# Rank loop of a mixture-of-experts dispatch: the one-hot times the row number on ACT instead of POOL

**Profiler page.** One profiled execution on the slowest core, in us unless ns is written; L12 is line 12 of the kernel. 1 busy time (PEld: TensorE's weight loads), 2 busy tenths in 40 slices (PEclk: granted clock), 3 DMA queues, 4 the chain that ended last, 5 costly groups with the idle time before them and its releaser, 6 DMA issues. The chain is left out here.

```text
span 1119.3 us, 27336 instructions
## 1 busy us (share of the span) xinstructions
PE 960.2 (86%) x6319; PEld 840.6 (75%) x6319; DVE 938.8 (84%) x2599; ACT 687.3 (61%) x1983; POOL 860.3 (77%) x1197
## 2 busy tenths in 40 slices
PE   7893599899713249999999999999999999997998
PEld 4353489888712238899999999999999999996676
DVE  7888657677757768999999999999999999997786
ACT  7640055555412246777777777777777777775886
POOL 5671667666377728999999999999999999996553
PEclk9999999999955559999999999999999999998899
DMA  8223159999634410000000000000000000000234
GB/s 222 63 87 133 44 202 323 341 339 339 212 96 133 127 57 21 20 20 19 18 18 18 18 18 18 18 18 18 18 17 17 18 18 17 17 18 6 76 110 115
DMA packets 89092, 95.33 MB, mean 85 GB/s; under 512 B 9426, under 2 KB 75132, under 8 KB 89052
## 3 DMA queue, kind: packets, MB, share of 16 engines
q1 hardware_dynamic: 84252, 85.05, 23.6%
q0 software_dynamic: 4800, 9.84, 3.5%
HBM read 25.37 MB, written 24.90 MB: 45 GB/s over the span
## 5 line engine op out<-in xcount | busy, mean ns | idle before, releaser
L1514 DVE SCALAR_TENSOR_TENSOR late<-bank,tap_col,late 128x255 f32<-128x255 f32 (+2 forms) x384 | 154.8, 472 | 0.0
L1504 DVE SCALAR_TENSOR_TENSOR late<-bank,tap_col,late 128x255 f32<-128x255 f32 (+2 forms) x192 | 92.1, 480 | 9.4 <-ACT late L1129 4.8
L525 POOL DMA_INDIRECT early<-xd,slot_row x82 | 79.5, 969 | 21.2 <-issue 14.0
L525 POOL DMA_INDIRECT early<-yd,pos_u x68 | 64.2, 944 | 30.4 <-issue 16.2
L611 POOL TENSOR_TENSOR late<-late 128x512 f32<-128x512 f32 x64 | 81.7, 1276 | 6.7 <-DVE late L1561 3.9
L766 PE MATMUL bank<-down_w,early 128*128 128x128 f32 x656 | 80.9, 278 | 0.0
L1049 ACT ACTIVATE early<-bank,up_w 128x256 f32<-128x256 f32 x164 | 68.7, 474 | 19.4 <-PE bank L756 19.3
L766 PEld LDWEIGHTS bank<-down_w,early 128*128 128x128 f32 x656 | 77.9, 194 | 0.0
L791 PE MATMUL bank<-ident,early 128*128 128x128 f32 x34 | 15.2, 448 | 71.8 <-ACT xT L1072 57.2
L1121 ACT ACTIVATE late<-bank,bias_col,tap_col 128x256 f32<-128x256 f32 x64 | 36.2, 565 | 63.0 <-PE bank L922 62.8
L1040 ACT CAST x_hi<-bank 128x256 fp32r<-128x256 f32 x41 | 15.3, 373 | 96.7 <-PE bank L776 96.5
(11 more groups left out here) (298 smaller groups left out, 3428.2 us busy)
## 6 DMA issues: line engine op xcount, KB each, us to landing
up_w<-arena SPq DMA_DIRECT2D x41, 514.0 KB
down_w<-arena SPq DMA_DIRECT2D x41, 448.0 KB, 4.0
out<-late SPq DMA_DIRECT2D x32, 256.0 KB, 2.3
rows_r<-sd SPq DMA_DIRECT2D x64, 102.0 KB
yd<-early SPq DMA_DIRECT2D x41, 128.0 KB, 4.2
sd<-up_w SPq DMA_DIRECT2D x34, 128.0 KB
late<-late SPq DMA_DIRECT2D x64, 64.0 KB, 1.9
hd<-down_w SPq DMA_DIRECT2D x16, 136.0 KB
```

Of the source, the lines that this page charges most:

```text
L525: g.indirect_dma_start(out=dst, out_offset=None, in_=src, in_offset=bass.IndirectOffsetOnAxis(ap=rows, axis=0)).then_inc(S[sem], 16)
L1504: v.scalar_tensor_tensor(out=acc[:, s, 2, j:T], in0=P_BC[:, 0:T - j], scalar=tap_col[:, 2, TAPS - 1 - j:TAPS - j], in1=acc[:, s, 2, j:T], ...
L1514: v.scalar_tensor_tensor(out=acc[:, s, n, j:T], in0=P_X[:, n * T:(n + 1) * T - j], scalar=tap_col[:, n, TAPS - 1 - j:TAPS - j], in1=acc[:, ...
```

**Old kernel.**

- median of 3 runs: 1119.41 us (1118.87 to 1122.56)
- the profiled execution's own time: 1121.03 us
- its span in the trace: 1119.3 us
- PE busy: 960.2 us (86%)
- DVE busy: 938.8 us (84%)
- POOL busy: 860.3 us (77%)
- ACT busy: 687.3 us (61%)
- rank loop, first comparison to `slot_row`: 104.86 to 132.85 us

**Reference program.**

```python
logits = xf @ router_w
gate_vals, idx = jax.lax.top_k(logits, K)      # K = 2
gates = jax.nn.softmax(gate_vals, axis=-1)
out = jnp.zeros_like(xf)
for e in range(E):                             # E = 8
    h = jax.nn.relu(xf @ w1[e] + b1[e]) @ w2[e] + b2[e]
    y = _layernorm(xf + h, gamma[e], beta[e])
    w = jnp.sum(jnp.where(idx == e, gates, 0.0), axis=-1)
    out = out + w[:, None] * y
```

**Change tried.** The multiply leaves POOL's stream, where it was one instruction per round over 4 x 82 elements with the row number broadcast along the last axis. It enters ACT's stream as two `Copy` activations per round, each over 2 x 82 elements, with the row number as their per-partition scale. The semaphores and the buffers are the same.

```diff
@@ POOL's stream
-            for c in range(NTILE // 2):
-                o, n = 4 * (c % 2), 2 * c
-                pool.wait_ge(S["x_hit"], c + 1)
-                wait_past(pool, "x_hotu", c - 1)
-                g.tensor_tensor(hi_row[:, o:o + 4, :].rearrange("p (s n) w -> p s n w", s=TOPK), hi_hot[:, o:o + 4, :].rearrange("p (s n) w -> p s n w", s=TOPK),
-                                row_id[:, n:n + 2].unsqueeze(1).unsqueeze(3).to_broadcast([P, TOPK, 2, NSL]), ALU.mult).then_inc(S["x_hotp"], 1)
-
@@ ACT's stream
+            for c in range(NTILE // 2):
+                o = 4 * (c % 2)
+                act.wait_ge(S["x_hit"], c + 1)
+                wait_past(act, "x_hotu", c - 1)
+                for j in range(2):
+                    last = a.activation(hi_row[:, o:o + 4, :].rearrange("p (s n) w -> p s n w", s=TOPK)[:, :, j, :],
+                                        hi_hot[:, o:o + 4, :].rearrange("p (s n) w -> p s n w", s=TOPK)[:, :, j, :], ACT.Copy,
+                                        scale=row_id[:, 2 * c + j:2 * c + j + 1])
+                last.then_inc(S["x_hotp"], 1)
+
```

**After the run.** Run time went down by 0.67%.

The kernel with the multiply on ACT took 1112.12 us (median of 6 runs, 1109.6 to 1114.36) against 1119.14 us (6 runs, 1116.74 to 1122.56): a ratio of 0.9933, with a 95% interval of 0.9916 to 0.995, or 5.6 to 9.4 us gained. The profiled execution took 1111.62 us, and its span is 1109.9 us.

The account below looks back on a forecast made before the run. DVE and POOL hindering each other bound the rank loop; 8.6 us from rounds plus 0.5 from the last multiply, about 9 off 1119.4, gave 1110.4, taken as 1110.8 us for waits; range 1108.8 to 1114.2.

Parts of the forecast that it names:

- DVE and POOL get in each other's way: Rank loop: DVE's comparison takes 0.50 us with POOL idle, 1.03 us beside POOL's multiply; a round takes 1.56 us.
- ACT's pair: Rank loop: two 164-element copies per round on ACT, estimated at 0.31 us each, about 0.6 us together.
- the way through the double buffer: Rank loop: lo_hot of round c+2 waits until PE has used round c; 2.37 less 0.41 us over two rounds, 0.98 us.
- DVE's own 1.02 us: Rank loop: undisturbed DVE round, 0.41 us plus 0.61 us, expected to set the round, just.
- The rounds: Rank loop: 16 x (1.56 - 1.02) = 8.6 us gained.
- the shorter last multiply: End of the rank loop: the last multiply is shorter, bringing slot_row another 0.5 us earlier.
- all of the gain reaches the end: After the rank loop: gathers and all that follows wait for slot_row, so the whole gain of about 9 us shows.
- waits between the engines: Allowance for some waits between engines: 1110.4 us taken as 1110.8.
- slow copies: Rank loop, likeliest shortfall: ACT's copies run slower than estimated; 1.3 us a round would leave 1115 us; no separate chance.
- weight load: Expert stage, other half of the likeliest shortfall: weight loads gate the first expert tiles; no separate size or chance.
- strided operands or a function table loaded anew: Rank loop: ACT rounds over 1.7 us would make it slower; at 2.0 us a round, 1127 us; chance of slower 0.04.

**Why the prediction was right, and which term was off.**

**The cause was right.** The prediction said that in the rank loop DVE and POOL get in each other's way: DVE's comparison of the high part took 0.50 us alone and 1.03 us beside POOL's multiply. After the change it took 0.49 us in every round, and the round fell from 1.56 to 1.04 us. That this was the collision, and not ACT being the faster engine in the chain, was shown by putting an idle multiply of the same shape back on POOL, on other data and with no engine waiting for it, with the real one left on ACT: the comparison took 1.03 us again, the round 1.55 us, and `slot_row` came at 132.3 us instead of 124.0. With half the elements in the idle multiply the comparison took 0.75 us and the round 1.28 us. This is the main cause of the measured gain: the 1.1 us POOL multiply stretched DVE's comparison by 0.53 us in every round but the first. The 16 steps from round to round became 0.52 us shorter, which is 8.3 us, and the last multiply took 0.76 us on ACT instead of 1.12 us on POOL, which saves another 0.36 us. Together that is 8.7 us, and `slot_row`, for which all that follows waits, came 8.64 us earlier.

In the kernel before, the first multiply and the comparison that ran into it were these:

```profile
105.43 1.12 POOL L532 TENSOR_TENSOR up_w<-early 128x328 fp32r<-128x328 f32 x1 [22.41 <-DVE early L1342]
105.88 1.03 DVE L1342 TENSOR_TENSOR early<-early 128x328 f32<-128x328 f32 x1
```

The comparison started 0.45 us into POOL's multiply and ended 0.36 us after it. With the idle multiply, full or half, it started 0.44 us in and ended 0.36 us after it as well. So it was held until shortly before POOL was done: 1.12 - 0.45 + 0.36 is the 1.03 us. The comparison of the low part, which had started before the multiply, kept its 0.68 us. The price in a round is therefore set by how much of POOL's instruction is left when the comparison starts, and not by all of its 1.12 us.

The Trainium skill, SBUF — State Buffer, section Who interferes with whom, says that a DVE instruction with two SBUF inputs contends with a GpSimd instruction that reads SBUF. In the section SBUF: two separate sides it says that whichever of the two starts first gets the shared ports for its whole instruction and that the other is blocked. The traces agree on who is stretched: the one that started second took 1.03 us instead of 0.49, the one that started first its 0.68. That it is the reads of the multiply that collide, and not its writes, no run here shows. A POOL memset in the same place, which reads nothing, left the loop at 1.04 us a round, but it took 0.37 us and was over before the comparison of the high part began.

**The term that was mis-sized: ACT's pair, and with it what sets the round.** The prediction put the two copies at 0.6 us, the way through the double buffer (DVE, ACT, PE and back to DVE) at 0.98 us a round, and let DVE's own 1.02 us set the round, "just". The pair took 0.76 us, 0.424 us for one copy of 164 elements where 0.31 had been interpolated from two other ACT rows. The chain then is 0.54 (comparison to ACT) + 0.76 (ACT) + 0.14 (to PE) + 1.05 (four matmuls) + 0.04 (back to DVE) less 0.43 us, which is 2.10 us for two rounds, or 1.05 a round; 1.04 was measured. The terms other than ACT's are within 0.03 us of the predicted ones. So it is the double buffer that sets the round now: PE was done with a buffer at 107.32 us, and DVE began to refill it at 107.36; every later refill of the loop comes 0.03 to 0.04 us after PE's end too. That holds for the buffers of the low part and of the product; the one-hot of the high part is freed by the engine that multiplies it, not by PE. The miss was small because the two bounds, 1.02 and 1.05 us, lie close together. The rounds gave 8.3 us where 8.6 was said, and the shorter last multiply 0.36 us where 0.5 was said: `slot_row` came 8.64 us earlier, where about 9 was predicted.

**That all of the gain reaches the end was right.** The gathers wait for `slot_row`, and the first expert tile reached ACT 8.49 us earlier. The median fell by 7.0 us (5.6 to 9.4) for 8.64 us in the loop. Two further pairs of kernels differ in this loop only: one pair with the idle multiply against a memset in its place, the other before and after the change with two unused declarations added to both. They gave 8.25 us for 8.3 in the loop and 9.3 us for 8.6. The 7.0 us of the first pair are thus no sign that the later stages keep a part of the gain: its interval holds the 8.64. The later stages scatter by more than what is missing. The kernel before and the same kernel with two unused declarations both write `slot_row` at 132.6 us, and their last gather of expert results starts at 392.8 us in the one and 390.8 in the other. Six runs of the kernel before alone lie between 1116.74 and 1122.56 us. The forecast of 1110.8 us had put 0.4 us aside for waits between the engines and so amounts to 8.6 us of gain, which is what the loop gave. That the two figures meet is in part luck, as the waits put aside stand for terms that were mis-sized in the sum. The 1.3 us from there to the measured 1112.1 us is within the scatter.

**The rivals.** The prediction named slow copies as the likeliest shortfall. They were slower than estimated, but ACT's pair of 0.76 us is still well below a round. No weight load gated the first expert tile: its first matmuls waited for the gathered rows (6.2 us), and the time from `slot_row` to the tile at ACT was 6.91 us, against 6.76 before. Each ACT pair took 0.75 to 0.76 us from the first round on, and ACT's rows in the loop hold the copies alone, so nothing there comes near the 1.7 us a round that the prediction had set for a loss by strided operands or a function table loaded anew.

**What to carry to other kernels.**

When an instruction takes twice its usual time in some rounds, look at what its neighbour engine does at that moment before counting waits: DVE showed no idle time here, its wait was inside the instruction. The first round, where the neighbour hasn't started, or an idle operation that nobody waits for, gives the price directly. What counts is how much of the neighbour's instruction is left when the stretched one starts. When work moves to an engine that doesn't collide, size the new link by a row of the same form on that engine, and then compare the buffer chain with the busiest engine: here they came to 1.05 and 1.02 us a round.

**What the runs showed of the hardware.**

ACT's copies aren't touched by any of this: 0.424 us each with POOL silent, with the full multiply beside them and with half of it.

DVE probably holds POOL up in turn. These are two of POOL's other multiplies by numbers broadcast along the last axis, in the kernel before (busy us, mean ns | idle before):

```profile
L577 POOL TENSOR_TENSOR late<-late,d_bc 128x512 f32<-128x512 f32 x64 | 66.8, 1043 | 0.0
L629 POOL TENSOR_TENSOR late<-late 128x256 f32<-128x256 f32 x64 | 39.4, 616 | 8.5
```

A line through the two gives, as an estimate, 0.74 us for 328 elements and 0.46 us for 164. In the rank loop they took 1.12 and 0.84 us, each 0.38 us more. There DVE's comparison of the low part had started 0.16 us before POOL's multiply and ran on for 0.52 us beside it. The memset, which reads nothing, took 0.372 us at the same place, and a line through POOL's memsets of 128 elements (0.208 us) and 512 (0.524 us) gives 0.373: it was not held up. No run has this multiply without DVE beside it, and the profile's spans on POOL are rough, so this stays an estimate.

DVE also meets POOL in the last stage, and where the meetings fall there is not set by the code of that stage. DVE's instruction there has one tensor input and two numbers per row, and not two tensors as in the rank loop; no experiment isolated this meeting. In the three kernels with extra POOL instructions in the rank loop, DVE's normalisation in the MLP was quicker than in the other four kernels (means of 581 to 589 ns against 696 to 701). The groups of the kernel after (busy us, mean ns | idle before):

```profile
L1589 DVE TENSOR_SCALAR late<-arena,late 128x128 f32 (+1 forms) x64 | 42.1, 701 | 0.3
```

and of the kernel with the idle multiply:

```profile
L1596 DVE TENSOR_SCALAR late<-arena,late 128x128 f32 (+1 forms) x64 | 35.0, 589 | 0.3
```

Single instructions of this line take from 0.33 to 1.40 us, and POOL's 128x512 additions run beside them. The lines of the final addition (ns min/median/max, first and last start), in the kernel after:

```profile
L1604 DVE TENSOR_TENSOR late<-bank,late x32: 677/691/693, 1034.0 to 1106.2; 128x512 f32<-128x512 f32 x32
```

and in the kernel with the idle multiply:

```profile
L1611 DVE TENSOR_TENSOR late<-bank,late x32: 677/691/692, 1041.0 to 1110.8; 128x512 f32<-128x512 f32 x32
```

From the first to the last of these additions the stage took 72.2 us in the one and 69.8 us in the other, 2.4 us less. This is 2.4 of the some 4 us by which the kernels with idle work ended below what their loop explains; the rest is not traced. The unused declarations don't do it: in the kernel before with them alone the stage ran from 1041.4 to 1113.8 us, 72.4 us. That the meetings of DVE and POOL fall differently is read from the durations; why they do, some 900 us after the rank loop and with the same instructions in that stage, was not tested and stays open.
